# The last four units of the expert layer: a high and a low part for the second product in place of plain float32

**Trace summary.** One profiled execution on the slowest core, in us unless ns is written; L12 is line 12 of the kernel. 1 busy time (PEld: TensorE's weight loads), 2 busy tenths in 40 slices (PEclk: granted clock), 3 DMA queues, 4 the chain that ended last, 5 costly groups with the idle time before them and its releaser, 6 DMA issues.

```text
span 151.5 us, 1975 instructions
## 1 busy us (share of the span) xinstructions
PE 137.9 (91%) x596; PEld 96.1 (63%) x596; DVE 90.8 (60%) x312; ACT 92.0 (61%) x154; POOL 21.6 (14%) x34
## 2 busy tenths in 40 slices
PE   7499998999969999999999979999999999999900
PEld 7247556997635666666667858888887687654500
DVE  1457296999941645784256974693675443952193
ACT  3055157849537575558799798999998482430100
POOL 2000022000220420123302020220220002310020
PEclk9999999999999999999999999999999999999975
DMA  3999930000007722422834099924444204050002
GB/s 34 222 417 434 422 168 0 4 0 0 0 4 244 173 37 39 69 40 66 263 53 69 8 253 254 232 70 90 98 91 94 69 0 69 2 138 4 0 0 69
DMA packets 6731, 16.30 MB, mean 108 GB/s; under 512 B 1032, under 2 KB 1456, under 8 KB 6336
## 3 DMA queue, kind: packets, MB, share of 16 engines
q1 hardware_dynamic: 4384, 12.15, 24.2%
q0 software_dynamic: 1904, 3.42, 13.5%
q10 hardware_dynamic: 432, 0.60, 1.2%
HBM read 12.18 MB, written 0.57 MB: 84 GB/s over the span
## 4 chain that ended last, share of the span: by engine, by line
PE 72%; DVE 15%; issue 4%; DMA 3%; POOL 2%; ACT 2%; ACTq 0%; DVEq 0%; POOLq 0%
PE bank L1171 16%; PE bank L1149 9%; PE bank L1153 8%; PE bank L1150 8%; PE bank L1166 4%; PE bank L1168 4%; PE bank L1167 4%; PE bank L1051 4%; DMA wl<-w_l 3%; DVE n_st L704 3%; POOL n_inv L430 2%; PE bank L1182 2%; PE bank L1175 2%; PE bank L1189 1%; DVE branch L912 1%
## 5 line engine op out<-in xcount | busy, mean ns | idle before, releaser
L545 ACT ACTIVATE w2m<-bank,wsm 128x512 f32<-128x512 f32 x48 | 32.8, 685 | 20.7 <-PE bank L1153 19.4
L1149 PE MATMUL bank<-hsh,w1h 128*128 128x512 f32 x64 | 35.0, 546 | 1.3 <-DVE w1l L689 1.3
L1153 PE MATMUL bank<-hsl,w1h 128*128 128x512 f32 x64 | 25.3, 395 | 0.0
L1150 PE MATMUL bank<-hsh,w1l 128*128 128x512 f32 x64 | 25.2, 394 | 0.0
L1171 PE MATMUL bank<-w2m,w2raw 128*128 128x512 f32 x48 | 24.2, 592 | 0.0
L878 DVE TENSOR_TENSOR hidl<-w2m,hidh 128x1024 fp32r<-128x1024 f32 x12 | 14.7, 1224 | 14.6 <-ACT hidh L549 14.6
L549 ACT ACTIVATE hidh<-bank,wsm 128x512 fp32r<-128x512 f32 x32 | 21.8, 681 | 0.0
L1149 PEld LDWEIGHTS bank<-hsh,w1h 128*128 128x128 f32 x64 | 12.0, 188 | 9.3 <-issue 7.3
L1150 PEld LDWEIGHTS bank<-hsh,w1l 128*128 128x128 f32 x64 | 12.1, 189 | 6.7 <-issue 5.3
L430 POOL TENSOR_TENSOR n_inv<-n_v,expo 128x4 f32<-128x4 f32 x7 | 7.2, 1025 | 53.9 <-DVE n_v L713 53.9
L478 ACT ACTIVATE branch<-bank,colt 128x512 f32<-128x512 f32 x10 | 6.9, 687 | 12.9 <-PE bank L1051 10.6
(11 more groups left out here) (172 smaller groups left out, 207.2 us busy)
## 6 DMA issues: line engine op xcount, KB each, us to landing
xb<-gates_all SPq DMA_DIRECT2D x8, 256.0 KB, 3.6
cg<-gates_all SPq DMA_DIRECT2D x8, 256.0 KB, 3.7
branch<-z POOLq DMA_DIRECT2D x7, 256.0 KB, 4.5
w1raw<-w SPq DMA_DIRECT2D x1, 1536.0 KB, 12.5
w2raw<-w SPq DMA_DIRECT2D x1, 1536.0 KB, 15.5
branch<-x POOLq DMA_DIRECT2D x6, 256.0 KB, 4.0
rot<-rot_all SPq DMA_DIRECT2D x1, 1536.0 KB, 7.8
wsm<-w_small SPq DMA_DIRECT2D x1, 730.0 KB, 8.2
```

Of the source, the lines that this page charges most:

```text
L545: ins = A_(chunk(hid, n), src, ACT.Relu, bias=b)
L1149: M(o, w1h[w][:, cs], flat(hsh, g), start=True, stop=False)
L1150: M(o, w1l[w][:, cs], flat(hsh, g), start=False, stop=False)
L1153: M(o, w1h[w][:, cs], flat(hsl, g), start=False, stop=True).then_inc(hid_mm, 1)
```

**Timings so far.**

| what | value |
|---|---|
| time, median of 3 runs | 153.69 us (153.4 to 153.82) |
| the profiled execution's own time / its span | 153.42 us / 151.5 us |
| busy: PE, VectorE, ScalarE, GpSimd | 137.9, 90.8, 92.0, 21.6 us |
| share of the chain that ended last: PE, VectorE | 72%, 15% |
| relu into `hidh` (L549), mean of one | 681 ns |
| subtraction into `hidl` (L878), mean of one | 1224 ns |
| last rows of the first half (L921, L925), from start to end | 131.86 to 133.78 us |
| last matmuls end, VectorE's last statistics begin | 143.7 us |

**Task.**

```
# h_flat: 1024 tokens x 128, 8 experts, 512 hidden features
hid  = relu(einsum('nd,edf->nef', h_flat, exp_w1) + exp_b1)
eout = einsum('nef,efd->ned', hid, exp_w2) + exp_b2
y    = einsum('ned,ne->nd', eout, combine)        # combine: top-2 gates
x    = x + y
# adapter, layer norm over the features, rotation:
h2   = expert(gelu(x @ down_W.T + down_b)) @ up_W.T + up_b
out  = rotate(layernorm(h2 + x))
```

**Patch.**

`LAST_SPLIT` goes from 28 to 32, so `split_unit(u)` holds for units 28 to 31 too: relu is written twice for them, the output product takes three rounded passes, and VectorE makes four more subtractions. The loop on VectorE still ends at unit 27; the four new calls of `split_hidden` are placed by hand.

```diff
-LAST_SPLIT = 28
+LAST_SPLIT = 32
...
-            for u in range(FIRST_SPLIT, LAST_SPLIT):
+            for u in range(FIRST_SPLIT, LAST_SPLIT - 4):
                 split_hidden(u)
...
+            split_hidden(LAST_SPLIT - 4)
+            split_hidden(LAST_SPLIT - 3)
             dve.wait_ge(rot_done, 16)
             root = last_stats(0)
+            split_hidden(LAST_SPLIT - 2)
             gate_out(NS - 3)
+            split_hidden(LAST_SPLIT - 1)
             last_rows(0, root)
             gate_out(NS - 2)
             add_direct(NS - 2)
```

**Outcome.** The edit cost 2.3% of the run time.

The changed kernel takes 157.40 us (median of 4 runs, 156.91 to 161.53) against 153.68 us before (153.40 to 153.82). The ratio is 1.0233, with a 95% interval of 1.0201 to 1.0264: slower by 3.6 us by the ratio, 3.7 us by the medians. Of five executions in all the ratio leaves out the slow one of 161.53 us; the four others took 156.91 to 157.71 us.

What follows compares the result with a forecast made beforehand. The prediction took TensorE to bound the kernel from 130 us on; token rows 3.2 us later, less 0.16 us from the last product, gave 153.69 + 3.05, about 156.75 us. It predicted 157.0 us, between 155.6 and 160.3.

Steps and rivals of the forecast that it cites:

- The saving on TensorE: Output products of units 28 to 31: eight chunks as three rounded passes (0.70 us) instead of plain float32 (0.86 us) save 1.3 us.
- ScalarE's eight more relus: Doubled relus of units 28 to 31 on ScalarE, 0.68 us each, added off TensorE; unit 29's ends near 129.7.
- The delay of the statistics: First half's last statistics on VectorE, behind unit 29's subtraction, start near 130.95 us instead of 127.58.
- The first stall of TensorE: At output 60, which needs unit 30's subtraction and slot 13's gating (to 136.45 us), TensorE, there at 134.7, stalls 1.8 us.
- The step that failed: VectorE after the first half's last rows (139.65 us): slot 14's gating and direct sum end at 141.1 us, before at 136.80.
- TensorE's second stall: Ahead of the second half's token rows, which wait for slot 14's direct sum, TensorE stalls 2.5 us.
- the delay of the token rows: Second half's token rows, waiting for the direct sum, begin near 141.1 us instead of 137.86, 3.2 us later.
- The clock: During the second stall the clock may fall to 1.2 GHz, adding some 3 us, near 160 us; chance one in four.

**Why the prediction was right, and which of its steps was short.**

The prediction was 157.0 us (155.6 to 160.3), slower with a chance of 0.92; measured were 157.40 us against 153.68 us, a ratio of 1.0233 (1.0201 to 1.0264). The direction, the size and the mechanism held, with one step that failed, on the way to the direct sum.

**The main cause, stated outright.** VectorE works in program order, and two of the four new subtractions were put ahead of, and two among, the statistics and gatings that TensorE's last products wait for. That made the direct sum of slot 14 late, and the second half's token rows began 3.7 us later (137.86 us before, 141.59 us after, both counted from the start of the first half's `adapter_up`). With the same work in another order on VectorE the kernel took 153.66 us, ratio 1.0027 (0.9961 to 1.0093). With only the four subtractions left out it took 152.31 us (ratio 0.9915). So the loss against before comes from the place of the added work, and neither from its amount nor from the passes; what the amount still costs in the better order is the saving of the passes.

**The saving on TensorE** was put at 8 x 0.16 = 1.3 us; with the subtractions left out, and so nothing in its way, it was 1.3 us (ratio 0.9915; 16.01 instead of 17.30 us from `adapter_up` to the last matmul's end). A pass took 0.23 us and a plain product 0.86 us. The Trainium skill's page "FP8 and Floating Point Precision", TensorE Precision Notes, says that true float32 goes through the array in four passes; 0.86 / 0.23 = 3.7 in this trace is in line with it. In the changed kernel this saving is lost in the stalls: with plain products put back, and relus and subtractions kept, the time was 156.83 us, ratio 1.0228, the same within the intervals.

**ScalarE's eight more relus** were counted only where a subtraction waits for them, and cost nothing by themselves: the kernel that took 152.31 us has them all.

**The delay of the statistics** was predicted well: VectorE would wait for the relu of unit 29 and subtract until 130.95 us, with the statistics from then on; measured was 130.85 us from the common mark. The first stall of TensorE was put at 1.8 us and was 1.7 us.

**The step that failed** is the one from the last rows to the direct sum: "slot 14's gating and direct sum at 141.1". It counted VectorE's own work alone. The direct sum also waits for the transfer that adds slot 13 and starts only when slot 13 is gated. With that gating late by 4.4 us, the transfer (4.1 us in this trace) landed last and held VectorE 0.87 us. The sum ended at 141.54 instead of 141.1, TensorE's second stall was 2.9 us instead of 2.5, and the delay of the token rows 3.7 us instead of 3.2. That the miss is 0.5 us and not 0.87 us is luck: VectorE's own work up to the sum was put 0.4 us too long (it was ready for the sum at 141.48 - 1.51 = 139.97 us, and would have ended it near 140.7 us). A term of 0.26 us is missing from the sum as well: behind a stall the stretch from the token rows to the last matmul takes 5.93 us at full clock, not 5.67 us. With both, the trace implies 153.68 + 3.73 - 0.16 + 0.26 = 157.5 us, where the sum was 156.75 us and 157.40 us was measured.

Two traces show the wait to be the transfer's. With slot 13's gating moved ahead of one subtraction, and nothing else changed, the wait was gone and the token rows began 0.84 us earlier; the kernel took 156.48 us (ratio 1.015, 1.009 to 1.021). With the direct sum moved ahead of 1.9 us of other work, it began no earlier and waited 2.73 us for the transfer. The wait is not there each time: in the kernel with plain products the transfer took 3.3 us, and there was none. In the changed kernel's trace, too, a transfer of 3.3 us would have landed at 138.15 + 3.3 = 141.45 us, just as VectorE came to the sum. Why the transfer took 3.3 us in one trace and 4.1 us in another isn't shown, and neither is whether the four executions of the changed kernel without a trace had this wait.

**The clock** was given one chance in four to add some 3 us. It did in one execution of five, the profiled one of 161.53 us: the granted clock was at 0.50 (1.2 GHz) when TensorE resumed after 2.9 us, and cost 2.85 us. The four others stayed within 156.91 to 157.71 us. With the second subtraction behind the statistics, the token rows began 1.6 us earlier, and the clock still fell in the trace, for 1.53 us; the kernel took 158.00 us. So the risk was real, and a stall shortened is not yet a risk removed.

**What to carry to other kernels.**

On an engine that works in order, price added work by what stands behind it in the program and who waits for that, not by the engine's idle time: with 4.9 us of subtractions on an engine that was 60% busy, the change cost 3.7 us or came out level, by their place. An instruction that waits for a late input (2.81 us here for unit 29's relu) should stand behind all that is ready. When a link of a chain moves, ask also for transfers that start from it: one that had landed in time before can become the last to end. And when two executions of a kernel are compared, count from a common mark ahead of the change: here 1.3 to 1.5 us of difference between traces lay far ahead of it.

**What the runs showed of the hardware.**

- The clock fell at no fixed distance from the last matmul. At the end of the kernel before it was 0.96 from 145 to 146 us, with the last matmul at 143.7; with the four subtractions left out, matmuls ended at 142.5 and the clock was still 1.00 from 145 to 146:

```profile
145.00:146.00 1.00, 0.00 (x0) 0.00 (x0) 1.00 (x5) 0.00 (x0) 0.20 (x1) 1.00 0.00 0
146.00:147.00 1.00, 0.00 (x0) 0.00 (x0) 0.93 (x4) 0.00 (x0) 0.00 (x0) 0.83 0.00 0
```

  Nor did the length of a stall decide: after one of 2.87 us it had fallen in one trace (the changed kernel) and not in another (the direct sum ahead of the rows), and after one of 2.27 us it fell even though matmuls had resumed. What decides was not tried. The Trainium skill's page "TensorE: Matmul & The Clock Gate", What's actually happening, says that the clock follows how busy TensorE has recently been, and that the monitor runs freely, not in step with the kernel; runs of one kernel that fall and don't are in line with that.
- The first eight 128x512 matmul records of the kernel took 5.14 us in the trace of before and 6.74 us in that of after, from code that is the same in both, with a granted clock of 1.00 in the rows of both. Over the eight traces there are two groups: 5.14 to 5.51 us in four, 6.49 to 6.74 us in the four others, and `adapter_up(0)` starts at 126.1 to 126.5 us in the first and at 127.7 to 127.9 us in the second. Part of the spread between executions of one kernel may come from there.
- The adding transfer of slot 13 (256 KB) took 3.3 to 4.1 us from issue to landing over eight traces; adding transfers earlier in the kernel took up to 8.5 us. The four traces with slow first products are also the four with 3.6 us and more; whether the two are connected isn't shown. An estimate by the Trainium skill's page "DMA: Bandwidth & Descriptors", Anatomy of one DMA (2.0 us and bytes over 436 GB/s) gives 2.6 us; the measured numbers decide, and here the transfer takes longer.
